# A two-layer MoE and attention block on eight cores: another load layout, other waits in the front, and a modelled order for the projections

**Profile.** The page is one execution under the profiler, slowest core; times in us unless marked ns, Lnnn a source line. Parts: engine busy times, 40 slices in busy tenths (PEclk is TensorE's granted clock), DMA queues, the critical chain, the costliest instruction groups (busy, mean ns, idle before and its releaser), DMA issues.

```text
span 310.0 us, 4906 instructions; the slowest of 8 cores (300.2 to 310.0 us)
## 1 busy us (share of the span) xinstructions
PE 263.3 (85%) x1733; PEld 153.1 (49%) x1733; DVE 199.7 (64%) x521; ACT 140.1 (45%) x222; POOL 51.8 (17%) x99
## 2 busy tenths in 40 slices
PE   0386489697998989797999999998999899989995
PEld 0354258472544544353464544554455445656673
DVE  1838979574237575738697999998997002436774
ACT  1374300202866464630555657555757887512200
POOL 2640653304633140400000000000000000001000
PEclk9996559899999988955658999999999999979999
DMA  6598600000401000000000000000000000000000
GB/s 161 148 285 187 187 0 0 3 3 4 134 2 68 2 0 0 0 0 3 1 1 3 0 4 1 2 0 4 2 0 3 4 0 3 2 0 0 19 17 33
DMA packets 7739, 9.98 MB, mean 32 GB/s; under 512 B 1464, under 2 KB 5824, under 8 KB 7712
## 3 DMA queue, kind: packets, MB, share of 16 engines
q1 hardware_dynamic: 7616, 9.37, 10.6%
q0 software_dynamic: 96, 0.26, 0.4%
HBM read 9.04 MB, written 0.52 MB: 31 GB/s over the span
## 4 chain that ended last, share of the span: by engine, by line
PE 61%; DVE 16%; issue 8%; DMA 6%; ACT 5%; POOL 3%; SPq 0%; DVEq 0%; ACTq 0%; POOLq 0%
PE psum L1004 12%; PE psum L1112 9%; PE psum L1180 7%; PE psum L1090 5%; PE psum L1054 5%; DVE pmax L1416 4%; PE psum L1026 3%; DMA xs<-x_dram 3%; PE psum L952 3%; PE psum L959 2%; DVE unread_max L1419 2%; PE psum L1033 2%; PE psum L1043 2%; DMA gx<-x_dram,idx 2%; POOL part L682 2%
## 5 line engine op out<-in xcount | busy, mean ns | idle before, releaser
L821 ACT ACTIVATE prob<-psum 128x1024 f32<-128x1024 f32 (+15 forms) x86 | 70.2, 847 | 40.8 <-PE psum L1100 40.2
L1004 PE MATMUL psum<-ks,qs 64*128 64x512 f32 x160 | 65.5, 535 | 9.4 <-DVE pmax L1416 4.8
L1416 DVE TENSOR_REDUCE pmax<-psum 128x1 f32<-128x512 f32 x96 | 61.3, 684 | 13.0 <-PE psum L1004 12.8
L1419 DVE CUSTOM_DVE_ANT_0 unread_max<-psum,mask_q 128x512 f32<-128x512 f32 x64 | 41.5, 686 | 14.3 <-PE psum L1004 14.3
L1004 PEld LDWEIGHTS psum<-ks,qs 64*128 64x128 f32 x160 | 26.9, 207 | 38.4 <-issue 30.5
L1090 PE MATMUL psum<-qs,ks 64*128 64x192 f32 (+15 forms) x256 | 42.3, 340 | 1.8 <-DMA qs<-mrow 0.9
L1112 PE MATMUL psum<-prob,vg 128*17 128x512 f32 (+15 forms) x512 | 38.4, 403 | 0.0
L808 ACT ACTIVATE ks<-psum,ones_row 128x512 fp32r<-128x512 f32 x32 | 20.6, 686 | 28.6 <-PE psum L1054 28.5
L1090 PEld LDWEIGHTS psum<-qs,ks 64*128 64x128 f32 x256 | 27.3, 196 | 12.6 <-ACT prob L821 7.2
L1054 PE MATMUL psum<-part,select 128*128 128x512 f32 x80 | 27.9, 480 | 2.0 <-POOL part L682 1.9
L1180 PE MATMUL psum<-wet_r,ks 128*128 128x512 f32 x96 | 26.2, 420 | 0.0
(11 more groups left out here) (178 smaller groups left out, 348.5 us busy)
## 6 DMA issues: line engine op xcount, KB each, us to landing
trig<-trig_dram SPq DMA_DIRECT2D x5, 512.0 KB, 3.4
xs<-x_dram SPq DMA_DIRECT2D x4, 512.0 KB, 8.1
wet_s<-wet_dram SPq DMA_DIRECT2D x4, 512.0 KB, 9.9
x_own<-x_dram SPq DMA_DIRECT2D x4, 128.0 KB, 6.5
out<-x_own SPq DMA_DIRECT2D x4, 128.0 KB, 1.7
wr_s<-wr_dram SPq DMA_DIRECT2D x1, 256.0 KB, 7.8
mask_q<-mask_q_dram SPq DMA_DIRECT2D x1, 256.0 KB, 7.4
wo_s<-wo_dram SPq DMA_DIRECT2D x1, 256.0 KB, 7.4
```

Of the source, the lines that this page charges most:

```text
L821: act.activation(prob[:, n % NPB, 2 * p:2 * p + 2, c0:Q], psum[:, 2 * p:2 * p + 2, c0:Q], ACT.Exp, scale=SCALE).then_inc(c_exp, 1)
L1004: pe.matmul(psum[:, slot.bank, :], qs[rows, ga, a * P:(a + 1) * P], ks[rows, ga, c * BLK:(c + 1) * BLK], start=True, stop=True).then_inc(c ...
L1416: dve.reduce_max(best, psum[:, slot.bank, :], AX_X).then_inc(c_read, 1)
L1419: dve.tensor_tensor_reduce(out=unread_max[:, slot.n % 2, :], in0=psum[:, slot.bank, :], in1=mask_q[:, :], scale=1.0, scalar=LOWEST, op0=AL ...
```

**Starting point.**

- median of 3 runs: 311.32 us (310.98 to 311.74)
- the profiled execution: 311.82 us
- its span, slowest core (core 5): 310.0 us
- spans of the eight cores: 300.2 to 310.0 us
- PE busy: 263.3 us (85%), 1733 matmuls
- DVE busy: 199.7 us (64%)
- ACT busy: 140.1 us (45%)
- POOL busy: 51.8 us (17%)
- DMA: 9.98 MB, mean 32 GB/s

**Task.**

```python
x = x + 0.5 * ffn(layernorm(x))
x = x + attn(layernorm(x))
x = x + 0.5 * ffn(layernorm(x))

def ffn(x):
    gates = softmax(x @ Wr.T + br)
    mask = gates > 0.5
    return sum over experts e of mask[e] * (x @ We[e].T + be[e])

def attn(x):
    cq, ckv = gelu(x @ wq + bq), gelu(x @ wkv + bkv)
    q = gelu(concat(cq @ wqc + bqc, rope(x @ wqr + bqr)))
    k = gelu(concat(ckv @ wkc + bkc, rope(x @ wkr + bkr)))
    v = ckv @ wv + bv
    return softmax(causal(q k^T / 4)) v @ wo + bo
```

**Patch.** What it does, part by part:

- x is laid out in HBM so that each partition's four rows of a block lie behind each other: a load of x has pieces of 4 KB in place of 1 KB. The index for the gather is a row of this layout, so `told` gets three more columns (512 n, t, 4 p), POOL three more `iota`, and DVE one more sum and another order (row number first). The loads of `x_own` still take pieces of 1 KB.
- SP waits for both gathers (`fetched0`, `fetched1`) before it issues the attention's weights and all that is behind them.
- ACT's exponentials of blocks 0 and 1 stand before the logits' bias of blocks 2 and 3.
- PE does 20 products of the identity with itself, read by nobody, ahead of everything, and 16 more between the expert bias and the turning of the gathered rows.
- The bias of `v` is a 65th row of `wv_s` against a row of ones in `ccT` (written by DVE at the start). ACT copies `v` out instead of DVE; the load of `bv_s` is gone.
- `sel` and `v` share the banks 2, 4, 5; `max` has 3, 6, 7.
- `block_steps()` orders the steps with a small model of the engines. What comes out: 42 `max` in place of 44 ahead of the attention, `rot` of rounds 2 to 4 one round earlier, between the `sel` steps of the round before, `v` of round 1 behind the `rot` of round 3, and the `max` pairs between other steps. The list from `rope 2` on begins: max pair, rot 3, v 1 0, v 1 1, plain 2, max pair, v 2 0, cc 3, max pair, two sel, max pair, two sel. It ends: sel 4 0 2, max pair, two sel, the last max pair of group 0, m_fold, two sel, a max pair of group 1, sel 4 1 3, m_turn 0. `STEPS` then begins with 6 `max` as before.

```diff
+TOLD = 6
...
-SHARED_EARLY = (3, 7)
-STACK_BANKS = (4, 5, 6)
+SHARED_EARLY = (3, 6, 7)
+RING_BANKS = (2, 4, 5)
 STACKS = G * PAIRS
-V_BANK = 2
...
@@ block_steps(): the old body (a fixed order for each round) is replaced by @@
+    order, waiting, ropes = [], [], []
+    free = {"pe": 0.0, "act": 0.0, "dve": 0.0, "pool": 0.0}
+    done = {}
+    ring, early = [], []
+    folded = False
+
+    def run(engine, name, ready, cost):
+        free[engine] = done[name] = max(free[engine], ready + 0.15) + cost
+
+    def give_ropes(until):
+        while ropes and done["added", ropes[0]] <= until and (ropes[0] == 0 or ("sel", ropes[0] - 1, 1, 3) in done):
+            r = ropes.pop(0)
+            order.append(("rope", r))
+            run("act", ("h1", r), done["added", r], 1.25)
+            run("pool", ("l1", r), done["h1", r], 1.3)
+
+    def ring_free():
+        return done[ring[-len(RING_BANKS)]] if len(ring) >= len(RING_BANKS) else 0.0
+
+    def candidates():
+        found = []
+        for r in range(ROUNDS):
+            if ("cc", r) not in done:
+                if r == 0 or ("gelp", r - 1) in done and (r < 3 or ("v", r - 2, 1) in done):
+                    found.append((done["gelp", r - 1] if r else 0.0, 2, ("cc", r)))
+                break
+        for r in range(ROUNDS):
+            if ("rot", r) not in done:
+                if r == 0 or ("h1", r - 1) in done:
+                    found.append((max(done["by", r - 1], done["h1", r - 1] - 2.5) if r else 0.0, 3, ("rot", r)))
+                break
+        for r in range(ROUNDS):
+            if ("plain", r) not in done:
+                if ("ccT", r) in done and (r == 0 or ("sel", r - 1, 0, 3) in done) and (r < 2 or ("v", r - 1, 1) in done):
+                    found.append((done["ccT", r], 1, ("plain", r)))
+                break
+        for r in range(1, ROUNDS):
+            left = [h for h in range(2) if ("v", r, h) not in done]
+            if left:
+                if ("ccT", r) in done:
+                    found.append((max(done["ccT", r], ring_free()), 5, ("v", r, left[0])))
+                break
+        for r in range(ROUNDS):
+            left = [(z, p) for z in range(2) for p in range(4) if ("sel", r, z, p) not in done]
+            if left:
+                z, p = left[0]
+                if (f"l{z}", r) in done:
+                    found.append((max(done[f"l{z}", r], ring_free()), 4, ("sel", r, z, p)))
+                break
         for entry in waiting:
+            g, c, a, p = entry
+            built = done["evac", c + 1, g * PAIRS + p]
+            two = early[-len(SHARED_EARLY) + 1] if len(early) >= len(SHARED_EARLY) - 1 else 0.0
+            found.append((max(built, two), 0 if free["dve"] < free["pe"] + 0.5 else 6, ("max", entry)))
+            break
+        return found
+
+    while True:
+        give_ropes(max(free["act"], free["pe"]))
+        found = candidates()
+        if not any(e[2][0] != "max" for e in found):
+            if ropes:
+                give_ropes(done["added", ropes[0]])
+                continue
+            if not any(e[2][0] == "max" and e[2][1][0] == 0 for e in found):
+                break
+        ready, _, step = min(found, key=lambda e: (max(e[0] + 0.15, free["pe"]), e[1]))
+        if step[0] == "max":
+            g, c, a, p = step[1]
+            waiting.remove(step[1])
+            order.extend([("max", g, 2 * p + e, a, c) for e in range(2)])
+            run("pe", step, ready, 0.45)
+            for e in range(2):
+                run("dve", ("read", step, e), done[step], 0.64)
+                early.append(done["read", step, e])
+            if not folded and g == 0 and (c, a) == (NBLK - 1, QT - 1) and not any(w[0] == 0 for w in waiting):
+                folded = True
+            continue
+        kind, r = step[0], step[1]
+        order.append(step)
+        run("pe", step, ready, {"cc": 1.9, "rot": 1.9, "plain": 0.95, "v": 0.87, "sel": 0.5}[kind])
+        ended = done[step]
+        if kind == "cc":
+            run("act", ("ccT", r), ended, 0.7)
+        elif kind == "plain":
+            run("act", ("gelp", r), ended, 0.7)
+            run("act", ("h0", r), done["gelp", r], 0.62)
+            run("pool", ("l0", r), done["h0", r], 1.3)
+        elif kind == "rot":
+            run("dve", ("by", r), ended, 2.25)
+            run("pool", ("added", r), done["by", r], 1.3)
+            ropes.append(r)
+        elif kind == "v":
+            run("act", ("vg", *step[1:]), ended, 0.64)
+            ring.append(("vg", *step[1:]))
+        elif kind == "sel":
+            _, r, z, p = step
+            ga = 4 * z + p
+            run("act", ("evac", r, ga), ended, 0.64)
+            ring.append(("evac", r, ga))
+            if r:
+                waiting.extend((ga // PAIRS, r - 1, a, ga % PAIRS) for a in range(r - 1, QT))
+                waiting.sort(key=lambda w: (w[0], w[1]))
+    if not folded:
+        order.append(("m_fold", 0))
+        for g, c, a, p in waiting[:2]:
+            order.extend([("max", g, 2 * p + e, a, c) for e in range(2)])
+    order.append(("m_turn", 0))
+    rings, used, before = [], 0, {}
+    for e in order:
+        if e[0] in ("sel", "v"):
+            bank = RING_BANKS[used % len(RING_BANKS)]
+            rings.append((*e, bank, before.get(bank)))
+            before[bank] = e
+            used += 1
+        else:
+            rings.append(e)
+    return rings
...
@@ loads (sync) @@
             def load_x(n):
                 sp.dma_start(xs[:, n * TPB:(n + 1) * TPB, :],
-                             given["x"][n * BLK:(n + 1) * BLK, :].rearrange("(t p) e -> p t e", p=P)).then_inc(a_x[n], 16)
+                             given["x"][n * BLK:(n + 1) * BLK, :].rearrange("(p t) e -> p t e", t=TPB)).then_inc(a_x[n], 16)
...
             sp.dma_start(be_s[:, :], given["be"]).then_inc(s_be, 16)
+            for u in range(2):
+                sp.wait_ge(ff[f"fetched{u}"], 16)
...
-                             given["x"].rearrange("(a q r) e -> q r a e", q=SHARE, r=P)[quarter, 0:OWN]).then_inc(d_w, 16)
+                             given["x"].rearrange("(a r q) e -> q r a e", q=TPB, r=P)[quarter, 0:OWN]).then_inc(d_w, 16)
@@ ACT @@
             keep_turned(2)
+            gates_scalar(ra, 0, slice(0, TPB))
             biased(2)
             keep_turned(3)
-            gates_scalar(ra, 0, slice(0, TPB))
+            gates_scalar(ra, 1, slice(TPB, 2 * TPB))
             biased(3)
...
+                elif e[0] == "v":
+                    _, r, h, bank, _ = e
+                    t = TPB * (r - 1) + 2 * h
+                    act.wait_ge(bs["v_mm"], 2 * (r - 1) + h + 1)
+                    act.copy(vg[:, t:t + 2, :, 0:HD], psum[:, bank, :].rearrange("p (t h w) -> p t h w", t=2, h=H)).then_inc(bs["v"], 1)
@@ PE @@
+            def unread(products):
+
+                for _ in range(products):
+                    pe.matmul(psum[:, 7, E:E + P], ident[:, :], ident[:, :], start=True, stop=True)
+
             pe.wait_ge(s_const, CONSTS)
+            unread(20)
             pe.wait_ge(s_router, 32)
...
                     pe.matmul(psum[:, 4 + u, 0:E], maskT[:, u, :], be_s[:, :], start=True, stop=True).then_inc(f["bias"], 1)
+                if i == 0:
+                    unread(16)
...
-                    _, r, h = e
-                    after(pe, bs["v"], 2 * (r - 1) + h)
+                    _, r, h, bank, last_step = e
+                    pe.wait_ge(bs["cc"], r + 1)
+                    ring_read(pe, last_step)
@@ DVE @@
-                dve.reduce_sum(token_of[:, :], psum[:, 3:6:2, 0:2], AX_X).then_inc(f["token"], 1)
+                dve.reduce_sum(row_of[:, :], psum[:, 3:6:2, 0:3], AX_X).then_inc(f["row"], 1)
+                dve.wait_ge(f["row"], i + 1)
+                dve.tensor_copy(idx[:, :], row_of[:, :]).then_inc(f["idx"], 1)
+                dve.reduce_sum(token_of[:, :], psum[:, 3:6:2, 3:5], AX_X).then_inc(f["token"], 1)
+                dve.tensor_copy(expert_of[:, :], psum[:, 3:6:2, 5]).then_inc(f["expert"], 1)
                 dve.wait_ge(f["token"], i + 1)
-                dve.tensor_copy(idx[:, :], token_of[:, :]).then_inc(f["idx"], 1)
-                dve.tensor_copy(expert_of[:, :], psum[:, 3:6:2, 2]).then_inc(f["expert"], 1)
```

More of the change, by code:

```diff
@@ L94, in block_steps @@
 def block_steps():
-    order, waiting = [("cc", 0), ("rot", 0)], []
-    stacks = 0
-    def stack(r, z, p):
-        nonlocal stacks
-        order.append(("sel", r, z, p))
-        stacks += 1
-        ga, c = 4 * z + p, r - 1
-        if r:
-            waiting.extend((ga // PAIRS, c, a, ga % PAIRS, stacks) for a in range(c, QT))
-            waiting.sort()
-    def pair(g_most=G):
-        for entry in waiting:
-            g, c, a, p, built = entry
-            if built + 2 <= stacks and g < g_most:
-                waiting.remove(entry)
-                order.extend([("max", g, 2 * p + e, a, c) for e in range(2)])
-                return True
-        return False
@@ L119, in block_steps @@
```

(47 more changed lines are left out.)

58 lines of the change are left out of this document (29 added, 29 removed).

**Effect.** The kernel now needs 4.4% less time.

The changed kernel takes 296.74 to 298.43 us in four runs, with a median of 297.86, against a median of 311.53 us (310.98 to 311.87) for the kernel before: a ratio of 0.9558 [0.9524, 0.9592] (in brackets here and below the 95% interval), so 13.8 us less, where 15.1 were forecast.

What follows compares the result with a forecast made beforehand. PE was taken as the bound in the projections, with gaps and half clock, behind a front of load and DVE/PE chains. From 311.82 us, -3.3 - 12.8 + 1.0 gave 296.7, forecast as 296.2 us against the median; range 289 to 306.

Steps and rivals of the forecast that it cites:

- The front: Everything ahead of the projections: its parts together were to give -3.3 us.
- 4 KB pieces: Loads of x at the start: larger pieces land earlier, blocks 0 and 1 both; -1.8 us, bounds 0 and -4.7.
- Twenty unread products: Start of PE: they bring the clock up early, so the first turnings run faster; -0.5 us, bounds 0 and -1.7.
- Exponentials: Front, ACT: moving them ends a DVE wait, but ranks come late next; 0 us, bounds 0 and -0.6.
- Gather and loads: Front, SP: loads issued behind the gather still land before the first `cc`; 0 us, bounds -0.2 and +3.
- Sixteen unread products: Ahead of the expert products: 3.9 us, fitting PE's wait for gathered rows, raising the clock; -1.0 us, bounds -2.6 and +1.
- The projections: First `cc` to `m_turn`: the new order closes gaps and keeps PE's clock, 67.5 us; -12.8 us, bounds -17 and -4.
- the gaps and the fall of the clock: Projections: small waits left plus one clock fall of 1.7 us, 5.6 us on top of PE's 61.9.
- The rival of a falling clock: Projections: the clock falls again for about 20 us; +8.5 us, 304.7 us in all, chance 0.18.
- the "more": Rival: no clock fall in the projections (-1.7 us) nor at the attention's start (-5.1); 289.4 us, chance 0.10.
- `m_turn` to the scores: Step from `m_turn` to the first scores: 5.3 us, bound by a copy and two small DMAs, stays.
- Behind it: Attention: two `max` fewer done ahead give DVE more work there; +1.0 us, bounds 0 and +1.3.

Runs made afterwards that it cites:

- The old order: The changed kernel with the fixed order of the projections' steps of the kernel before, all else kept: 308.83 us, ratio 0.9953.
- One pair put back: The changed kernel with one pair of group 1's maxima more among the projections, ahead of the attention: 294.64 us, ratio 0.9482.
- the filled wait: The changed kernel with the fixed projection order of the kernel before, plus nine unread products in PE's 2.23 us wait in round 4: 304.91 us, one run.
- the loads early: The changed kernel without SP's two waits for the gather, so the projections' weights load as in the kernel before: 297.86 us, ratio 0.9608.

**Why the prediction was right, and where it missed.**

The total (forecast 296.2, measured 297.9) and its main cause were right; four of its terms were not, and part of the total is luck. The front gave 2.6 us less than forecast and the attention took 2.6 more, while the projections and the step to the scores gave 2.7 more than forecast, which hid half of it.

**The front, forecast -3.3.** Between the slowest cores the first `cc` comes 2.0 us earlier (70.73 to 68.77), as a mean of the cores 0.7.
- *4 KB pieces, -1.8*: oversized. They give 0.3 us at the index by one comparison, less than the scatter there. The working followed block 1 and stopped there; block 1 did gain, 1.1 us by the pieces alone (8.25 to 7.13), but block 2 then waits for its own load (10.73 to 10.67). The working's share, 6 of 8.1, also puts block 1's 9.61 at 7.1 and not at 7.8. The Trainium skill (DMA: Bandwidth & Descriptors, section "Why small descriptors are slow (HBM only)") counts about 3 cycles a packet beside 32 for every KB; the landing fell from 7.8 to 7.2 us, 8%, which is near its rule, and its 0.5 us was the better figure. The comparison with `trig` was between loads with and without others in the queue, and `trig` still lands in 3.6.
- *Twenty unread products, -0.5*: undersized. The kernel without them is about 1 us later at the index (0.3 of it x's) and 2.3 us slower by the medians, 1.5 by the mean span. That it is PE's clock in the turnings was right.
- *Exponentials, 0*: right, with the ranks late next, as named.
- *Gather and loads, 0*: right within what can be told; SP's last issue ahead of the first `cc` was over at 47.5 us on core 1.
- *Sixteen unread products, -1.0*: this step failed. The price of 0.24 us came from the turning of x, which is one MATMUL a tile. An unread product is two MATMULs, and sixteen took 5.95 us, 0.37 each, not 3.9 in all. So they outlasted the wait that was to hide them and gave back by delay, 1.1 us, the 0.9 us that they won by clock: nothing in the time.

**The projections, forecast -12.8, measured -14.6.** The mechanism was right and the sum close: 67.5 us forecast, 64.6 measured. Of the terms, PE's work of 61.9 held (a `v` of 65 rows costs as 64); the gaps and the fall of the clock, 5.6 in the sum, came to 2.3 on six cores and 3.8 on two. The old order kept its 18.7 us of low clock with every other part of the change in place, so it is the order that takes them away. The rival of a falling clock did not come true; the "more" was half true, here but not in the attention.

**`m_turn` to the scores, forecast unchanged**: 0.9 us less. The transposes run at the full clock, 0.60 us against 1.05. The rest may be the product and the two maxima that the old list has behind `m_turn`, ahead of the scores on PE and DVE; with the old order alone the step took 5.8 us again.

**Behind it, forecast +1.0, measured +3.6**: this step failed too, with the largest miss in us. The term counted the two maxima as DVE's time, with 1.3 us as its bound. What they delay is the transfer of the maxima at the groups' boundaries (3.6 us of waits instead of 0.9), and behind the longest of these waits the clock falls for 7 us and more on half of the cores. One pair put back gave 3.9 us. The bound of 1.3 was none, as it left out what waits for the engine.

**What to carry to other kernels.**

A list that removes an engine's waits can be worth more than the waits: with them went 17.8 us of half clock here, worth at most 8.9 of the order's 11.8 us. A part of it followed a 2.2 us wait, as the filled wait shows; the rest stood at a run of products paced by another engine. When work is moved out of one stage, price it at the stage that gets it, with the transfer at its boundary, and not at its busy time. Filler must end before what it fills is over: take its price from its own kind of instruction at the low clock, and count the instructions that one call makes.

**What was not expected of the hardware.**

- Filling a wait of 2.23 us with 18 unread MATMULs (2.17 us) kept the granted clock full behind it, on the six cores that had it: 1.20 us for four MATMULs of 128x512 instead of 2.08. They run at 0.12 us each here, and at 0.19 us in the 5.95 us of the sixteen, where the clock was low at first.
- PE can be shown busy without a gap and still lose its clock: seven MATMULs of 64x512 that DVE paced are one group of 4.38 us, behind a wait of 0.4; the clock fell at its start (134.6 and 135.1 us) and was low behind it in both kernels.
- What unread products bring does not always last. In the kernel with 1 KB pieces (core 5) they end at 9.37 us, the first turning at 11.39 still takes 1.07 us, and the second and third, behind one more wait of 1.47, take 1.94 and 1.97; on core 1 of the changed kernel all four take 1.06 to 1.09. It is not the pieces that decide: the clock falls near 13 us on three cores of that kernel, but with 4 KB pieces on one of the changed kernel (core 7, below), on four with the loads early and on six with one pair more. That last kernel also has the latest index of those with the changed front, 30.87 us.

```profile
13.36 1.97 PE L964 MATMUL psum<-ident,xs 128*128 128x128 f32 x8 [2.81 <-DVE xs L1337]
```
